# A graph network's first edge stage: two one-hot tensors made by comparisons with a scalar per partition, and the filter's bias added in PSUM in place

## The chip, the cores and the metric

One core of one Trainium2 chip runs the kernel as one program. The metric is device microseconds of that core; the kernel before has a median of 3396.71 us in 3 runs (3392.91 to 3405.16).

## What is computed

Four graph layers run one after the other on 3125 nodes with 128 features and 53125 edges, sorted by destination, each behind a layer norm and a ReLU, with a residual. The first layer is the one that matters here. For every edge a filter is made from its distance, multiplied with the source node's projected row and summed at the destination:

```python
rbf = jnp.exp(-(distances[:, None] - centers) ** 2 / (2.0 * width * width))
cut = 0.5 * (jnp.cos(jnp.pi * distances / CUTOFF) + 1.0) * (distances <= CUTOFF)
W = (jax.nn.silu(rbf @ fw1 + fb1) @ fw2 + fb2) * cut[:, None]
messages = (h[src] @ pw + pb) * W
agg = jax.ops.segment_sum(messages, dst, num_segments=num_atoms)
```

The second layer averages the sources' rows over the edges of a node, the third sums rows and edge attributes, the fourth is a gated network of four rounds. Everything is float32.

## The kernel before, in words

The stage in question is `edges_filter_and_counts` (L1680). It takes the edges in 104 groups of 512, each of T = 4 tiles of 128 edges. A group is one step of a pipeline; the engines' instruction streams are written out by hand, and every engine runs the same four steps (u = 0 to 3) as a round of a loop (`groups`, L85), 26 rounds in all. `At(r, u, n)` is the group n steps ahead; its `two` picks one of two buffers and its `slot` one of four. Semaphores order the engines. The helper `wait` (L78) drops waits for zero or less.

The work of one group:

- GpSimd gathers the 512 source rows from a table with four indirect DMAs (`gather_straight`, L1499, DMA at L1505), into a ring of four buffers; a buffer is free when the message product of four groups earlier is done (`s_msg`). SyncE loads distances and edge attributes.
- ScalarE squares and exponentiates distances (L1736, L1742), makes half of the hidden activation's input (`halves`, L1750), its tanh (L1757), and copies four blocks of counts out of PSUM (`kept`, L1764). In a step of group j its order is halves(j+2), kept(j, 0), tanh(j+2), kept(j, 1), squared(j+4), kept(j, 2), basis(j+4), kept(j, 3).
- TensorE, in a step of group j: `up(j+3)` (L1800), `count(j, 0)`, `count(j, 1)` (L1815, L1818), the sums of group j-1 (L1828 attributes times `onehot`, L1832 messages `filt` times `weighted`), `count(j, 2)`, `count(j, 3)`, and `down(j+2)` (L1808), which makes the filter of group j+2 into PSUM `ps_filt[j.two]`. That bank held the filter of group j, so `down` first waits (L1806) until VectorE has taken group j from it.
- VectorE, in a step of group j: `hot(j+1)` (L1868: `onehot`, 128 x 4 x 64, the place of each edge's destination in a window of 64 nodes), `coded(j+1)` (four `key` comparisons at L1884, `carry` at L1885, `low` at L1887: one-hots in bf16 from which TensorE makes a count matrix for the later layers), `hidden(j+2)` (L1861: finishes silu from ScalarE's tanh), `weigh(j+1)` (L1875: `onehot` times the cutoff), the bias addition (L1907: PSUM `ps_filt` plus bias into SBUF `filt`, signals `s_biased`), the message product (L1910: `filt` times gathered rows, in place, signals `s_msg`), and `add(j-2)` (L1897: adds the sums from PSUM at the group's window).

`key` is made by `tensor_scalar`, with a scalar per partition from `k.key`; `low`, `carry`, `onehot` and `weighted` by `tensor_tensor` with operands broadcast along one dimension.

Of the kernel before, what the change touches and what calls it, by code (L numbers as in the profile page):

```python
# [23 lines left out]
P = 128  # L24
N = 3125
W = 64
# [9 lines left out]
T = 4  # L36
# [4 lines left out]
U = 4  # L41
# [36 lines left out]
def wait(eng, sem, value):  # L78

    if isinstance(value, int) and value <= 0:  # L80
        return
    eng.wait_ge(sem, value)
# [62 lines left out]
def mat(k, i, n=1):  # L145
    return k.mats[:, i * P:(i + n) * P]
# [11 lines left out]
def wide(k, name, n=TC):  # L158

    i = WIDE[name]  # L160
    return k.wide[:, i * P:(i + 1) * P].unsqueeze(1).broadcast_to([P, n, P])
# [1518 lines left out]
def edges_filter_and_counts(nc, k):  # L1680

    with Tensors(nc, k, "e0") as t:
        rows = t.sb("rows", [P, U, T, P])
# [5 lines left out]
        filt = t.sb("filt", [P, 2, T, P])  # L1689
        onehot = t.sb("onehot", [P, U, T, W])  # L1690
        weighted = t.sb("weighted", [P, U, T, W])
        low = t.sb("low_onehot", [P, U, T, P], BF16)
# [3 lines left out]
        ps_filt = [t.ps(f"filt{i}") for i in range(2)]  # L1696
# [4 lines left out]
        s_sq, s_rbf, s_up, s_half, s_tanh, s_hid, s_down, s_biased, s_msg = (  # L1701
            t.sem(n) for n in ("sq", "rbf", "up", "half", "tanh", "hid", "down", "biased", "msg"))
        s_hot, s_weighted, s_code, s_tile, s_kept, s_sum, s_acc = (
            t.sem(n) for n in ("hot", "weighted", "code", "tile", "kept", "sum", "acc"))
# [3 lines left out]
        @block.gpsimd  # L1708
        def _(pool):
            gather_straight(pool, k, k.dram["t128"], rows, s_rows, s_msg)  # L1710
# [82 lines left out]
        @block.tensor  # L1793
        def _(pe):
            def up(j):
                if not j.exists:
                    return
                pe.wait_ge(s_rbf, j.g + 1)
                wait(pe, s_half, j.g - 1)
                pe.matmul(ps_hid[j.two][:], k.fw1[:], rbf[:, j.two, :], start=True, stop=True).then_inc(s_up, 1)  # L1800

            def down(j):
                if not j.exists:
                    return
                pe.wait_ge(s_hid, j.g + 1)
                wait(pe, s_biased, j.g - 1)  # L1806
                for q in range(T):
                    last = pe.matmul(ps_filt[j.two][:, q * P:(q + 1) * P], hid[:, j.two, q * P:(q + 1) * P], mat(k, MATS["fw2"]), start=True, stop=True)  # L1808
                last.then_inc(s_down, 1)

            def count(j, q, begins):

                pe.wait_ge(s_code, j.g + 1)
                wait(pe, s_kept, j.g * T + q - 1)
                last = pe.matmul(ps_count[q % 2][:, 0:KEYS], low[:, j.slot, q, :], key[:, j.two, q, :], start=True, stop=begins)  # L1815
                if not begins:
                    before, p = (j.slot, q - 1) if q else ((j.slot - 1) % U, T - 1)
                    last = pe.matmul(ps_count[q % 2][:, 0:NT], low[:, before, p, :], carry[:, before, p, :], start=False, stop=True)  # L1818
                last.then_inc(s_tile, 1)

            def sums(j):
                if not j.exists:
                    return
                pe.wait_ge(s_attr[j.slot], 16 * (j.round + 1))
                pe.wait_ge(s_hot, j.g + 1)
                wait(pe, s_acc, j.g - 1)
                for q in range(T):
                    pe.matmul(ps_sum[j.two][:, 0:W], attr[:, j.slot, q, :], onehot[:, j.slot, q, :], start=q == 0, stop=q == T - 1)  # L1828
                pe.wait_ge(s_weighted, j.g + 1)
                pe.wait_ge(s_msg, j.g + 1)  # L1830
                for q in range(T):
                    last = pe.matmul(ps_sum[j.two][:, W:2 * W], filt[:, j.two, q, :], weighted[:, j.slot, q, :], start=q == 0, stop=q == T - 1)  # L1832
                last.then_inc(s_sum, 1)

            warm(pe, k, ps_filt[0])
            up(At(0, 0))
            up(At(0, 1))
            down(At(0, 0))
            up(At(0, 2))
            down(At(0, 1))  # L1840

            def step(r, u):
                j = At(r, u)
                up(At(r, u, 3))
                count(j, 0, isinstance(r, int) and r == 0 and u == 0)
                count(j, 1, False)
                sums(At(r, u, -1))
                count(j, 2, False)
                count(j, 3, False)
                down(At(r, u, 2))  # L1850

            groups(pe, step)
            sums(At(R - 1, U - 1))

        @block.vector
        def _(dve):
            def hidden(j):
                if not j.exists:
                    return
                dve.wait_ge(s_tanh, j.g + 1)  # L1860
                dve.scalar_tensor_tensor(out=hid[:, j.two, :], in0=hid[:, j.two, :], scalar=1.0, in1=half[:, j.two, :],  # L1861
                                         op0=ALU.add, op1=ALU.mult).then_inc(s_hid, 1)

            def hot(j):
                if not j.exists:
                    return
                wait(dve, s_sum, j.g - U + 1)
                dve.tensor_tensor(onehot[:, j.slot], k.place[:, :, bass.ds(j.g, 1)].broadcast_to([P, T, W]),  # L1868
                                  k.iota[:].unsqueeze(1).broadcast_to([P, T, W]), ALU.is_equal).then_inc(s_hot, 1)

            def weigh(j):
                if not j.exists:
                    return
                dve.wait_ge(s_hot, j.g + 1)
                dve.tensor_tensor(weighted[:, j.slot], onehot[:, j.slot], k.cut[:, bass.ds(j.g * T, T)].unsqueeze(2).broadcast_to([P, T, W]),  # L1875
                                  ALU.mult).then_inc(s_weighted, 1)

            def coded(j):

                if not j.exists:  # L1880
                    return
                wait(dve, s_tile, (j.g - 1) * T)
                for q in range(T):
                    dve.tensor_scalar(key[:, j.two, q, :], k.codes[:], k.key[:, bass.ds(j.g * T + q, 1)], None, ALU.is_equal)  # L1884
                dve.tensor_tensor(carry[:, j.slot], k.carry[:, bass.ds(j.g * T, T)].unsqueeze(2).broadcast_to([P, T, NT]),  # L1885
                                  k.codes[:, 0:NT].unsqueeze(1).broadcast_to([P, T, NT]), ALU.is_equal)
                dve.tensor_tensor(low[:, j.slot], k.low[:, bass.ds(j.g * T, T)].unsqueeze(2).broadcast_to([P, T, P]),  # L1887
                                  k.codes[:, 0:P].unsqueeze(1).broadcast_to([P, T, P]), ALU.is_equal).then_inc(s_code, 1)

            def add(j):  # L1890
                if not j.exists:
                    return
                window = window_of(dve, k, j.g)
                dve.wait_ge(s_sum, j.g + 1)
                wait(dve, s_acc, j.g)
                acc = k.two[:, :, bass.ds(window, W)]
                dve.tensor_tensor(acc, acc, ps_sum[j.two][:, 0:2 * W].rearrange("p (a w) -> p a w", a=2), ALU.add).then_inc(s_acc, 1)  # L1897

            def step(r, u):
                j = At(r, u)  # L1900
                hot(At(r, u, 1))
                coded(At(r, u, 1))
                hidden(At(r, u, 2))
                weigh(At(r, u, 1))
                dve.wait_ge(s_down, j.g + 1)
                wait(dve, s_sum, j.g - 1)
                dve.tensor_tensor(filt[:, j.two], ps_filt[j.two][:].rearrange("p (q f) -> p q f", q=T), wide(k, "fb2"), ALU.add).then_inc(s_biased, 1)  # L1907
                dve.wait_ge(s_biased, j.g + 1)
                dve.wait_ge(s_rows[u], rows_count(k, j))
                dve.tensor_tensor(filt[:, j.two], filt[:, j.two], rows[:, u], ALU.mult).then_inc(s_msg, 1)  # L1910
                add(At(r, u, -behind))

            dve.memset(rbf[:], 0.0).then_inc(s_clear, 1)
            dve.memset(k.counts[:, N * NT:COUNTED], 0).then_inc(s_clear, 1)
            hot(At(0, 0))
            coded(At(0, 0))
            weigh(At(0, 0))
            hidden(At(0, 0))
            hidden(At(0, 1))
            groups(dve, step)  # L1920
            for u in range(U - behind, U):
                add(At(R - 1, u))
# [1225 lines left out]
```

## Time and profile before

| | |
|---|---|
| median of 3 runs | 3396.71 us (3392.91 to 3405.16) |
| the profiled execution | 3392.65 us, its span 3390.5 us |
| busy, share of the span | TensorE 86%, weight loads 72%, VectorE 68%, GpSimd 65%, ScalarE 48% |
| mean granted TensorE clock | 0.943 |
| the stage of the change | message products from 75.4 to 611.2 us, 104 of them |

Line numbers (L1907) are those of the kernel file, and the tensors of this stage begin with `e_in_`. Times of instructions are nanoseconds where a view says so and microseconds otherwise. An instruction's start in the timeline may lie before the end of the one ahead of it on the same engine: what an instruction occupies is the distance to the next start. PEld is TensorE's weight load, and a float32 product shows as two matmuls, so four products are "x8". "[0.57 <-DVE ...]" is the engine's idle time before an instruction and what ended it.

### The profile page before, as it was taken

The page shows a single profiled execution, that of the slowest core. Times are in us where ns is not written, and L with a number is a line of the kernel's source. Part 1 is how long each engine was busy: PE and PEld are TensorE (multiplying, and loading weights), DVE is VectorE, ACT ScalarE, POOL GpSimd, SP SyncE. Part 2 cuts the span into 40 slices and gives each one's busy share as a digit, 9 for nine tenths or more (in the row PEclk, how much of TensorE's full clock was granted, in tenths as well). Part 3 has the DMA queues.
Part 4 walks back from the last instruction along what each step waited for, and adds up shares of the span by engine and source line. Part 5 has one row for each costly group of instructions (what it writes and reads, how often), then busy time and mean ns, then how long its engine had stood idle before and what let it go on. Part 6 is the DMA issues. An engine that isn't in the chain of part 4 may idle for free. (4 is left out here: it accounts for less than half of the span.)

```text
span 3390.5 us, 76065 instructions
## 1 busy us (share of the span) xinstructions
PE 2907.5 (86%) x19027; PEld 2424.6 (72%) x19027; DVE 2297.8 (68%) x5290; ACT 1621.1 (48%) x2830; POOL 2216.4 (65%) x2173
## 2 busy tenths in 40 slices
PE   5888888699997988887799999988888887888885
PEld 3677666444455877877588888768878876888775
DVE  6999988663334555655677777767777776676676
ACT  4777777586653222222344444434333334444443
POOL 5777777232223777776477777467777756777775
PEclk9999999799997999999899999999999988888987
DMA  3444443000004767766699999788888868888884
GB/s 122 125 119 123 122 117 113 13 1 0 10 19 138 219 210 216 214 213 188 215 325 323 324 323 324 244 268 267 260 261 260 258 188 281 266 261 261 260 269 145
DMA packets 432233, 666.69 MB, mean 197 GB/s; under 512 B 70790, under 2 KB 206152, under 8 KB 431897
## 3 DMA queue, kind: packets, MB, share of 16 engines
q1 hardware_dynamic: 338970, 420.29, 37.1%
q0 software_dynamic: 93184, 245.50, 24.9%
q8 instruction: 31, 0.51, 0.1%
q14 instruction: 48, 0.39, 0.0%
HBM read 533.99 MB, written 131.53 MB: 196 GB/s over the span
## 5 line engine op out<-in xcount | busy, mean ns | idle before, releaser
L889 POOL DMA_INDIRECT g_in_rows<-t,g_in_idx x1664 | 1654.8, 994 | 669.8 <-issue 449.4
L2700 ACT ACTIVATE g_in_sig<-g_in_new 128x512 f32<-128x512 f32 x416 | 262.5, 631 | 1179.4 <-DVE g_in_new L2873 1168.6
L2744 PE MATMUL g_in_new<-g_in_dst_rows,g_in_onehot_t 128*128 128x256 f32 x1664 | 542.8, 409 | 85.0 <-ACT g_in_onehot_t L2687 78.0
L1505 POOL DMA_INDIRECT e_in_rows<-t,all_src x416 | 425.4, 1023 | 128.0 <-issue 125.6
L2873 DVE TENSOR_TENSOR g_in_new<-g_in_new,g_in_rows 128x512 f32<-128x512 f32 x416 | 286.1, 688 | 289.3 <-DMA g_in_rows<-t,g_in_idx 254.6
L963 PE MATMUL g_in_sum<-g_in_onehot,g_in_sig 128*128 128x64 f32 x3328 | 453.6, 281 | 0.0
L963 PE MATMUL g_in_sum<-g_in_onehot,g_in_gated 128*128 128x64 f32 x3328 | 431.0, 274 | 14.0 <-DVE gated_in_acc L990 14.0
L2747 PEld LDWEIGHTS g_in_new<-all_mats,g_in_e 128*128 128x128 f32 x2496 | 402.4, 203 | 38.7
L963 PEld LDWEIGHTS g_in_sum<-g_in_onehot,g_in_gated 128*128 128x128 f32 x3328 | 418.8, 197 | 14.8 <-DVE g_in_gated L2877 14.4
L963 PEld LDWEIGHTS g_in_sum<-g_in_onehot,g_in_sig 128*128 128x128 f32 x3328 | 418.8, 197 | 0.0
L2747 PE MATMUL g_in_new<-all_mats,g_in_e 128*128 128x128 f32 x2496 | 403.0, 287 | 0.0
L2744 PEld LDWEIGHTS g_in_new<-g_in_dst_rows,g_in_onehot_t 128*128 128x128 f32 x1664 | 273.0, 201 | 143.2 <-issue 87.1
L2877 DVE TENSOR_TENSOR g_in_gated<-g_in_sig,g_in_rows 128x512 f32<-128x512 f32 x416 | 295.0, 709 | 97.3 <-ACT g_in_sig L2700 83.9
L2678 ACT ACTIVATE g_in_relu<-g_in_new_in,layers_in_shift_edge,layers_in_scale_edge 128x512 f32<-128x512 f32 x416 | 324.0, 802 | 59.8 <-DMA g_in_dst_rows<-t_dst 59.0
L2771 PE MATMUL g_in_t<-all_ident,g_in_new 128*128 128x128 f32 x1248 | 197.9, 282 | 143.5 <-DVE g_in_new L2873 143.0
L944 DVE TENSOR_TENSOR g_in_onehot<-all_place,all_iota 128x256 f32<-128x256 f32 x416 | 173.6, 418 | 199.4 <-PE g_in_sum L963 193.4
L2036 POOL CAST e_in_moving<-counts_in_counts 128x1024 f32<-128x1024 uint8 (+1 forms) x49 | 88.9, 1815 | 286.8 <-PE e_in_sum L2050 238.9
L2771 PEld LDWEIGHTS g_in_t<-all_ident,g_in_new 128*128 128x128 f32 x1248 | 140.2, 142 | 173.0 <-DVE g_in_new L2873 137.2
L1764 ACT ACTIVATE counts_in_counts<-e_in_count 128x350 f32 x416 | 193.2, 464 | 132.2 <-PE e_in_count L1818 128.2
L2024 ACT ACTIVATE e_in_moving<-counts_in_counts 128x1024 f32<-128x1024 uint8 (+3 forms) x119 | 203.6, 1735 | 57.6 <-PE e_in_sum L2050 56.0
L2706 ACT ACTIVATE g_in_new_t<-g_in_t 128x512 f32<-128x512 f32 x312 | 184.3, 591 | 79.8 <-PE g_in_t L2771 69.3
L2848 DVE BATCH_NORM_STATS2 g_in_stat<-g_in_new_t 128x6 f32<-128x512 f32 x312 | 213.5, 684 | 0.0
(248 smaller groups left out, 4755.3 us busy)
## 6 DMA issues: line engine op xcount, KB each, us to landing
g_in_new_in<-new SPq DMA_DIRECT2D x416, 256.0 KB
new<-g_in_new_t SPq DMA_DIRECT2D x312, 256.0 KB
g_in_e_in<-in_attr_t SPq DMA_DIRECT2D x208, 256.0 KB
g_in_e_in<-e SPq DMA_DIRECT2D x208, 256.0 KB
e_in_attr<-in_attr SPq DMA_DIRECT2D x104, 256.0 KB
g_in_rows<-t,g_in_idx POOLq DMA_INDIRECT x1664
g_in_dst_rows<-t_dst SPq DMA_DIRECT2D x832, 32.0 KB
e<-g_in_e SPq DMA_DIRECT2D x104, 256.0 KB
```

Of the source, the lines that this page charges most:

```text
L889: pool.indirect_dma_start(out=rows[:, u, q, :], out_offset=None, in_=table, in_offset=bass.IndirectOffsetOnAxis(ap=idx[:, u * T + q:u * T ...
L963: last = pe.matmul(ps[:, a * W:(a + 1) * W], tile, self.onehot[:, slot, q, :], start=n == 0, stop=n == len(tiles) - 1)
L1505: pool.indirect_dma_start(out=rows[:, u, q, :], out_offset=None, in_=table, in_offset=bass.IndirectOffsetOnAxis(ap=k.src[:, g * T + q:g * ...
L2024: act.activation(self.moving[:, n % self.SLOTS, 0:of, 0:size(c)], part, ACT.Copy).then_inc(self.s_by_scalar, 1)
L2678: last = act.activation(out[:, j.two, :], values[:, j.slot, :], ACT.Relu, bias=k.shift_edge[:, l:l + 1], scale=k.scale_edge[:, l:l + 1])
L2700: act.activation(sig[:, j.two], new[:, j.two], ACT.Sigmoid).then_inc(s_sig, 1)
L2744: pe.matmul(ps_new[j.two][:, 2 * n * P:2 * (n + 1) * P], onehot_t[:, j.two, n * P:(n + 1) * P], dst_rows[:, j.slot, :], start=True, stop=F ...
L2747: last = pe.matmul(ps_new[j.two][:, q * P:(q + 1) * P], e[:, j.slot, q * P:(q + 1) * P], wC, start=False, stop=q == 2 * n + 1)
L2771: last = pe.transpose(ps_t[j.two][:, q * P:(q + 1) * P], new[:, j.two, q, :], k.ident[:])
L2848: dve.bn_stats(stat4[:, j.slot, :], new_t[:, j.slot, 0:ELAST if j.last else GE]).then_inc(s_bn, 1)
L2873: dve.tensor_tensor(new[:, j.two], edge_terms, rows[:, u, :, 0:P], ALU.add).then_inc(s_new, 1)
L2877: dve.tensor_tensor(gated[:, j.two], sig[:, j.two], rows[:, u, :, P:2 * P], ALU.mult).then_inc(s_gated, 1)
```

## The change

`low` and `weighted` are each made by four `tensor_scalar` instructions in place of one `tensor_tensor`. `weighted` no longer comes from `onehot` but from the comparison itself, followed by a multiplication with the cutoff, and it waits for its buffer (`s_sum`) instead of for `onehot` (`s_hot`). The bias is added in the PSUM bank in place; the message product reads the bank and writes `filt`. The wait for `filt` to be free (`s_sum`) moves behind the bias addition. `down` waits for the message product (`s_msg`) instead of the bias addition (`s_biased`).

```diff
@@ down, on TensorE
                 pe.wait_ge(s_hid, j.g + 1)
-                wait(pe, s_biased, j.g - 1)
+                wait(pe, s_msg, j.g - 1)
@@ weigh, on VectorE
-                dve.wait_ge(s_hot, j.g + 1)
-                dve.tensor_tensor(weighted[:, j.slot], onehot[:, j.slot], k.cut[:, bass.ds(j.g * T, T)].unsqueeze(2).broadcast_to([P, T, W]),
-                                  ALU.mult).then_inc(s_weighted, 1)
+                wait(dve, s_sum, j.g - U + 1)
+                for q in range(T):
+                    last = dve.tensor_scalar(weighted[:, j.slot, q, :], k.iota[:], k.place[:, q, bass.ds(j.g, 1)], k.cut[:, bass.ds(j.g * T + q, 1)],
+                                             ALU.is_equal, ALU.mult)
+                last.then_inc(s_weighted, 1)
@@ coded, on VectorE
-                dve.tensor_tensor(low[:, j.slot], k.low[:, bass.ds(j.g * T, T)].unsqueeze(2).broadcast_to([P, T, P]),
-                                  k.codes[:, 0:P].unsqueeze(1).broadcast_to([P, T, P]), ALU.is_equal).then_inc(s_code, 1)
+                for q in range(T):
+                    last = dve.tensor_scalar(low[:, j.slot, q, :], k.codes[:, 0:P], k.low[:, bass.ds(j.g * T + q, 1)], None, ALU.is_equal)
+                last.then_inc(s_code, 1)
@@ step, on VectorE
                 dve.wait_ge(s_down, j.g + 1)
+                bank = ps_filt[j.two][:].rearrange("p (q f) -> p q f", q=T)
+                dve.tensor_tensor(bank, bank, wide(k, "fb2"), ALU.add).then_inc(s_biased, 1)
+                dve.wait_ge(s_biased, j.g + 1)
                 wait(dve, s_sum, j.g - 1)
-                dve.tensor_tensor(filt[:, j.two], ps_filt[j.two][:].rearrange("p (q f) -> p q f", q=T), wide(k, "fb2"), ALU.add).then_inc(s_biased, 1)
-                dve.wait_ge(s_biased, j.g + 1)
                 dve.wait_ge(s_rows[u], rows_count(k, j))
-                dve.tensor_tensor(filt[:, j.two], filt[:, j.two], rows[:, u], ALU.mult).then_inc(s_msg, 1)
+                dve.tensor_tensor(filt[:, j.two], bank, rows[:, u], ALU.mult).then_inc(s_msg, 1)
```

## Rows read from the trace of the kernel before

**Rows 1.** Views of lines L1907, L1910: ns min/median/max, first and last start us.

```profile
L1907 DVE TENSOR_TENSOR e_in_filt<-e_in_filt,all_wide_rows x104: 677/683/691, 74.7 to 606.3; 128x512 f32<-128x512 f32 x104
...
L1910 DVE TENSOR_TENSOR e_in_filt<-e_in_filt,e_in_rows x104: 691/692/719, 75.4 to 611.2; 128x512 f32<-128x512 f32 x104
```

**Rows 2.** Busy time by stretch: PE, PEld, DVE, ACT, POOL busy (instructions), PEclk, DMA share, GB/s.

```profile
180.00:285.00 105.00, 92.43 (x705) 73.85 (x704) 95.06 (x246) 82.60 (x167) 80.32 (x81) 1.00 0.41 121
```

**Rows 3.** Waits from 55 to 615 us: us in total, times, longest us.

```profile
PE e_in_filt L1808 <- DVE e_in_filt L1907: 67.5, 102, 1.5
...
DVE e_in_hid L1861 <- ACT e_in_hid L1757: 19.9, 39, 7.2
```

**Rows 4.** Timeline from 303 to 309 us, one step: start us, us, instruction.

```profile
303.60 0.69 DVE L1907 TENSOR_TENSOR e_in_filt<-e_in_filt,all_wide_rows 128x512 f32<-128x512 f32 x1
...
304.32 0.69 DVE L1910 TENSOR_TENSOR e_in_filt<-e_in_filt,e_in_rows 128x512 f32<-128x512 f32 x1
...
304.43 1.13 PE L1808 MATMUL e_in_filt<-all_mats,e_in_hid 128*128 128x128 f32 x8 [0.57 <-DVE e_in_filt L1907]
...
305.40 1.02 PE L1800 MATMUL e_in_hid<-e_in_rbf,all_fw 128*128 128x512 f32 x2
...
306.26 0.31 PE L1815 MATMUL e_in_count<-e_in_key_onehot,e_in_low_onehot 128*128 128x350 bf16 x1
...
306.70 0.47 ACT L1764 ACTIVATE counts_in_counts<-e_in_count 128x350 f32 x1 [0.93 <-PE e_in_count L1818]
306.83 0.69 DVE L1887 TENSOR_TENSOR e_in_low_onehot<-all_low,all_codes 128x512 bf16<-128x512 f16 x1
307.06 0.62 ACT L1757 ACTIVATE e_in_hid<-e_in_half 128x512 f32<-128x512 f32 x1
...
307.71 0.69 DVE L1861 SCALAR_TENSOR_TENSOR e_in_hid<-e_in_hid,e_in_half 128x512 f32<-128x512 f32 x1 [0.20 <-ACT e_in_hid L1757]
...
308.32 0.42 DVE L1875 TENSOR_TENSOR e_in_weighted<-e_in_onehot,all_cut 128x256 f32<-128x256 f32 x1
...
308.66 0.68 DVE L1907 TENSOR_TENSOR e_in_filt<-e_in_filt,all_wide_rows 128x512 f32<-128x512 f32 x1
```

**Rows 5.** Timeline of VectorE from 317.3 to 319 us.

```profile
317.37 0.68 DVE L1887 TENSOR_TENSOR e_in_low_onehot<-all_low,all_codes 128x512 bf16<-128x512 f16 x1
317.97 0.69 DVE L1861 SCALAR_TENSOR_TENSOR e_in_hid<-e_in_hid,e_in_half 128x512 f32<-128x512 f32 x1
```

**Rows 6.** View of line L1505, the gathers: ns min/median/max, first and last start us.

```profile
L1505 POOL DMA_INDIRECT e_in_rows<-t,all_src x416: 940/945/2074, 56.6 to 607.6; - x139
```

**Rows 7.** Prices on VectorE: timeline at 25 us, line L299, groups by form.

```profile
25.32 0.15 DVE L313 TENSOR_SCALAR all_cols<-all_cols 128x1 f32<-128x1 f32 x1
25.39 0.14 DVE L314 TENSOR_SCALAR all_cols<-all_cols 128x1 f32<-128x1 f32 x1
...
L299 DVE TENSOR_SCALAR prep_step<-prep_step x1: 378/378/378, 21.3 to 21.3; 128x416 f32<-128x416 f32 x1
...
L1884 DVE TENSOR_SCALAR e_in_key_onehot<-all_codes,all_key 128x350 bf16<-128x350 f16 x416 | 102.3, 310 | 0.0
...
L2558 DVE TENSOR_TENSOR g_in_node_part<-gated_in_acc,g_in_node_near 128x128 f32<-128x128 f32 x92 | 26.2, 284 | 0.0
...
L2152 DVE SCALAR_TENSOR_TENSOR e_in_scaled<-e_in_out,e_in_rdeg,all_wide_rows 128x128 f32<-128x128 f32 x24 | 6.8, 344 | 22.3 <-PE e_in_out L2120 22.3
```

**Rows 8.** TensorE's timeline, 517 to 532 us; one stretch, columns as in group 2.

```profile
518.06 1.13 PE L1808 MATMUL e_in_filt<-all_mats,e_in_hid 128*128 128x128 f32 x8 [1.20 <-DVE e_in_filt L1907]
...
529.07 2.05 PE L1808 MATMUL e_in_filt<-all_mats,e_in_hid 128*128 128x128 f32 x8 [1.46 <-DVE e_in_filt L1907]
530.91 1.78 PE L1800 MATMUL e_in_hid<-e_in_rbf,all_fw 128*128 128x512 f32 x2
...
529.00:532.40 3.40, 3.33 (x10) 2.36 (x11) 2.97 (x9) 0.51 (x1) 2.48 (x4) 0.50 0.44 127
```

**Rows 9.** GpSimd's timeline from 203 to 205.5 us.

```profile
204.49 1.05 POOL L1505 DMA_INDIRECT e_in_rows<-t,all_src  x1 [0.30 <-issue]
```

## The prediction

> **What bounds the kernel now.** The change lies in the first edge stage, so I read the kernel there. The rows of the two lines that the change rewrites come first: the bias addition starts at 74.7 us for the first group and at 606.3 for the last, 104 in all, so one group (a "step" below) takes 531.6 / 103 = 5.16 us [rows 1]. The busy times by stretch come next: in an undisturbed stretch of 105 us VectorE is busy 95.06 us, TensorE 92.43, ScalarE 82.60 and GpSimd 80.32, at a granted clock of 1.00 [rows 2]. Nobody is idle for long and nobody is full, which points at a ring through several engines and not at one engine. The list of waits names its seam: TensorE waited 67.5 us, in 102 of 104 steps, in front of the second filter product (L1808) for VectorE's bias addition (L1907) [rows 3].
>
> The timeline closes the ring [rows 4]. Bias addition at 303.60; the product that may overwrite that kind of bank at 304.43 (0.83 later); the next up product 305.40 (0.97); the first count product 306.26 (0.86); ScalarE's first copy of counts 306.70 (0.44); its tanh 307.06 (0.36); VectorE's `hidden` 307.71 (0.65); `weigh` 308.32 (0.61); bias addition again 308.66 (0.34). The sum is 5.06 us, the whole step. The order in the code explains each link: `tanh` stands behind `kept(j, 0)` on ScalarE, `count` and `up` stand behind `down` on TensorE, and `down` waits for `s_biased`.
>
> Two other limits lie close. VectorE alone: `low` starts 306.83 and `hidden` 0.88 later, where an unhindered pair has 0.60 (317.37 to 317.97) [rows 4, 5]. VectorE itself would need 5.06 - 0.28 = 4.78 us. The difference to 5.06 is its own wait for tanh. GpSimd: its 416 gathers start from 56.6 to 607.6 us, 5.31 us per four [rows 6]. It starts a ring of buffers ahead and is caught up late in the stage; the last message product waits and starts only at 611.2, 4.9 us behind its bias addition [rows 1].
>
> **The change part by part.** I cost each edit by its place in that ring.
>
> *`down` waits for `s_msg` and not for `s_biased`.* This is the edit that counts. The bias goes into the bank in place, the multiplication with the gathered rows now reads the bank, and so the bank is free only after it. The multiplication starts 0.72 behind the bias addition (303.60 to 304.32) and lasts about as long (0.69 and 0.69) [rows 4]. So `down` starts 0.72 later, and behind it in TensorE's queue stand `up`, both first count products and through them `kept`, `tanh`, `hidden`. Nothing of the ring runs beside it. Cost: **+0.72 us** a step. TensorE's idle 0.57 in front of L1808 [rows 4] was no slack; it is the ring's own wait. In return, nothing is won: the wait for `s_sum`, now behind the bias addition, is for a sum one step older than the products that run just then, so it was satisfied before and cost nothing.
>
> *Bias written to PSUM, product read from it.* No row has VectorE writing PSUM. Bounds: with its input in PSUM the addition takes 0.683, and the product with both inputs in SBUF 0.692 [rows 1], so the side of an input hardly shows. I allow 0.06 either way for the output (the size of the price of one more operand, below) and take 0, nearest to these two rows.
>
> *`weigh` as four comparisons of 64 elements.* It lies in the ring, between `hidden` and the bias. Before: one instruction, 0.34 to the next start [rows 4]. A start-to-start time for a tiny TENSOR_SCALAR is 0.07 (25.32 to 25.39); an element costs (0.378 - 0.14) / 415, some 0.57 ns, so 64 cost 0.04: together just over 0.10, the lower bound, 0.42 for four [rows 7]. A scalar read per partition costs about 0.06 (0.344 with one against 0.284 without, 128 elements, though other operations) [rows 7], and this instruction has two. The upper bound is the `key` comparison of the same kind, 350 elements and one such scalar: it lasts 0.310, and instructions here start some 0.08 before the one ahead ends (`weigh` lasts 0.42 and occupies 0.34 [rows 4]), so 0.23, or 0.92 for four. I take 0.19 (0.10 plus one and a half of those scalars), nearer the `key` row because of its kind: 0.76 for four, **+0.42** (bounds +0.08 and +0.58). The dropped wait for `s_hot` is worth nothing, since `hot` stands ahead in the same queue with `coded` and `hidden` between; the new wait for `s_sum` repeats one that `hot` has passed.
>
> *`low` as four comparisons of 128.* By the same rows 0.19 each, 0.76 for 0.60: +0.16 (bounds -0.20 and +0.32). It stands before `hidden`, outside the ring. Its cover is VectorE's own slack. VectorE alone then needs 4.78 + 0.42 + 0.16 = 5.36 a step, against a ring of over 6, so it costs nothing; were the ring not there, it would cost those 0.16. TensorE needs `low` only one step later. The 0.10 by which the mean of 5.16 exceeds the ring of 5.06 is late gathers and the loop's own delay on VectorE; both fall under a ring of over 6, so I start from 5.06.
>
> By the Trainium skill, VectorE: DVE Perf Modes, its section on the TRN2 errata (58 + FD/Accel cycles at 0.96 GHz) both kinds would take an estimated 94 ns apiece, 0.38 for four. By that the `key` row would occupy 0.15; the trace has 0.23. With the page's figure and an unchanged clock the ring would be 5.82 and the time about 3460, still slower.
>
> *The clock.* TensorE's idle in front of `down` grows from 0.57 to 0.57 + 0.72 + 0.42 = 1.71 us in every step. In this stage `down` takes 1.13 and `up` 1.02 at a granted clock of 1.00 (2.4 GHz) [rows 2, 4]. After an idle stretch of 1.20 `down` still took 1.13; after one of 1.46 the granted clock stood at 0.50 (1.2 GHz), `down` took 2.05 and `up` 1.78 [rows 8]. Both lie in the ring, so such a fall costs up to 0.92 + 0.76 = 1.68 us. A slow stretch also fills the idle that brought it, so I bound the rate by one fall in two steps: 0 to 0.84 a step. I take half, **+0.40**.
>
> **Sum.** A step is 5.06 + 0.72 + 0.42 + 0.40 = 6.60. GpSimd's 5.31 is then below it, so its late waits go, and the last message product follows its bias directly. The last message ends at 74.7 + 103 x 6.60 + 0.72 + 0.69 = 755.9, against 611.2 + 0.69 = 611.9 before: +144.0. The rest of the kernel does not change. The profiled execution took 3392.65, so 3536.7; the median of the runs shown is 4.1 above that execution, so **3541 us**.
>
> **The rivals.**
>
> *The clock holds.* If idle stretches of 1.7 in steps that are otherwise dense don't lower it, the step is 6.20 and the last message ends at 714.7: +102.8, 3500. For it: one case of 1.46 is thin evidence. Against: the new idle is longer than that case, and it comes in every step. Chance 0.31. The lower bounds with it give 5.06 + 0.72 + 0.08 - 0.06 = 5.80 and 3458.
>
> *Gathers starve.* A gather that began beside the `key` comparisons took 1.05 where the median gather takes 0.945 [rows 6, 9]. The change has twelve such comparisons a step for four. If that price triples, GpSimd needs 5.31 + 0.22 = 5.53, hidden. Only if gathers stopped for the whole of the new eight (1.52 us) would GpSimd need 6.83 and bind: last gather 56.6 + 103.75 x 6.83 = 765, and with the 3.6 us from last gather to last product of now (607.6 to 611.2) about 3554. Chance 0.04. The Trainium skill, SBUF — State Buffer, "Who interferes with whom", says that VectorE in a two-port mode and GpSimd fully block each other, descriptors of its DMAs included; the 1.05 above shows far less than a full block by `key`.
>
> *Not slower.* TensorE's later wait would be harmless if the ring stayed under GpSimd's 5.31: then the gathers set the end as now, and the time is 3397. Its place is the wait at L1806. It decides where bias, message and `weigh` together add under 0.25 to the ring. Even the cheapest `weigh` leaves 0.72, so this needs a link in my ring that is no dependency. For it: only 19.9 us of waits for tanh are counted, in 39 steps [rows 3]. Against: the links add up to the step to 0.01. Chance 0.05, which includes that the new text isn't what runs (another path, or the comparisons in a form that saves VectorE much).
>
> **How the numbers follow.** The forecast has 0.60, the three rivals 0.31, 0.04 and 0.05. High end: `weigh` at 0.92, PSUM +0.06 and a fall in every second step give 7.26 and 3609; all three at once are unlikely, so I stop at 3590. Low end 3460, the clock's rival with its cheap bounds; that leaves about 0.15 out. A measurement of this kernel can tell about 0.5%, 17 us, from no change. Every case but the last is slower by over 60 us: slower 0.95; same 0.04, faster 0.01 from the last.
>
> **What would show it.** In the changed profile TensorE's wait in front of L1808 is for the message product and not the bias, 1.2 to 1.8 us in nearly every step; bias additions are 6.2 to 6.9 apart; each `weigh` comparison occupies about 0.19; waits for gathered rows are nearly gone; the granted clock shows falls inside the stage. It is wrong if steps stay near 5.1 to 5.3, if `down` starts before the message product ends, or if time is lost outside 60 to 760 us.

## The result, and the profile after

The changed kernel takes 3612.67 us (median of 4 runs, 3601.08 to 3615.38) against 3400.39 before (4 runs): the ratio is 1.0619 with an interval of 1.06 to 1.0637, slower, as forecast. But it is 71.7 us over the 3541 of the prediction and 22.7 above the upper end of its range. The ring held; the sum was too small, and more than half of what is missing lies in one term, the clock's. (The median of before was 3396.71 in the three runs that the prediction had.)

The busy line of the page after (its span is 3598.0 us):

```profile
PE 3006.3 (84%) x19027; PEld 2491.9 (69%) x19027; DVE 2375.2 (66%) x5914; ACT 1618.8 (45%) x2830; POOL 2192.1 (61%) x2173
```

Lines 1910 and 1914 (bias addition and message product) of the changed kernel answer to [rows 1]; columns as there:

```profile
L1910 DVE TENSOR_TENSOR e_in_filt<-e_in_filt,all_wide_rows x104: 687/694/890, 74.4 to 812.8; 128x512 f32<-128x512 f32 x104
...
L1914 DVE TENSOR_TENSOR e_in_filt<-e_in_filt,e_in_rows x104: 690/691/692, 75.4 to 813.5; 128x512 f32<-128x512 f32 x104
```

A step is now (812.8 - 74.4) / 103 = 7.17 us for 5.16. The last message product ends at 814.2 for 611.9, 202.3 us later; the two profiled executions differ by 3601.1 - 3392.7 = 208.4, so all but some 6 us is in this stage. The missing 71.7 us are thus 58.3 in the stage (202.3 for the 144.0 of the sum), some 6 behind it, and 7.5 because the median of the changed kernel lies 11.6 above its profiled execution (3612.67 - 3601.08), where the prediction added 4.1.

The waits from 55 to 840 us answer to [rows 3], and the stretch from 100 to 600 us to [rows 2]:

```profile
POOL e_in_rows L1505 <- DVE e_in_filt L1914: 244.7, 100, 3.8
...
PE e_in_filt L1808 <- DVE e_in_filt L1914: 166.2, 88, 2.5
DVE e_in_hid L1861 <- ACT e_in_hid L1757: 156.1, 104, 6.3
```

```profile
100.00:600.00 500.00, 386.12 (x2331) 302.19 (x2331) 373.26 (x1239) 272.61 (x549) 264.54 (x275) 0.82 0.30 86
```

TensorE waits for the message product, VectorE for tanh in all 104 steps, GpSimd for free buffers, and in the whole list no wait for gathered rows is left. Every engine is less busy than before, which is what a longer ring looks like. The granted clock of the stretch is 0.82.

The ring of an undisturbed step, in the timeline from 300 to 315 us, answers to [rows 4]:

```profile
307.79 1.13 PE L1808 MATMUL e_in_filt<-all_mats,e_in_hid 128*128 128x128 f32 x8 [2.04 <-DVE e_in_filt L1914]
...
308.75 1.02 PE L1800 MATMUL e_in_hid<-e_in_rbf,all_fw 128*128 128x512 f32 x2
...
309.61 0.31 PE L1815 MATMUL e_in_count<-e_in_key_onehot,e_in_low_onehot 128*128 128x350 bf16 x1
...
310.05 0.47 ACT L1764 ACTIVATE counts_in_counts<-e_in_count 128x350 f32 x1 [2.41 <-PE e_in_count L1818]
310.41 0.62 ACT L1757 ACTIVATE e_in_hid<-e_in_half 128x512 f32<-128x512 f32 x1
...
311.06 0.69 DVE L1861 SCALAR_TENSOR_TENSOR e_in_hid<-e_in_hid,e_in_half 128x512 f32<-128x512 f32 x1 [0.66 <-ACT e_in_hid L1757]
...
311.68 1.05 DVE L1876 TENSOR_SCALAR e_in_weighted<-all_iota,all_place,all_cut 128x64 f32<-128x64 f32 x4
...
312.57 0.75 DVE L1910 TENSOR_TENSOR e_in_filt<-e_in_filt,all_wide_rows 128x512 f32<-128x512 f32 x1
...
313.35 0.69 DVE L1914 TENSOR_TENSOR e_in_filt<-e_in_filt,e_in_rows 128x512 f32<-128x512 f32 x1
...
314.19 1.02 PE L1808 MATMUL e_in_filt<-all_mats,e_in_hid 128*128 128x128 f32 x7 [1.91 <-DVE e_in_filt L1914]
```

From `down` (307.79) to `down` (314.19) are 6.40 us. The links from `down` to `weigh` are those of [rows 4] to 0.01: 0.96, 0.86, 0.44, 0.36, 0.65, 0.62. New are `weigh` at 0.89 (311.68 to 312.57) for 0.34, and the message product between bias and `down` (0.78 and 0.84). In other undisturbed steps bias to message product takes 0.73 and the step 6.34; the first step of a round takes 6.54. One step earlier the same two products ran slowly, after 1.91 us of idle:

```profile
299.89 2.04 PE L1808 MATMUL e_in_filt<-all_mats,e_in_hid 128*128 128x128 f32 x8 [1.91 <-DVE e_in_filt L1914]
...
301.73 1.52 PE L1800 MATMUL e_in_hid<-e_in_rbf,all_fw 128*128 128x512 f32 x2
```

That step took 7.90 from `down` to `down`.

### The profile page after: what moved, and what is told of

Read it like the earlier page. It is cut to its first block and busy times, and to the rows that moved or that the text cites. A ratio compares the mean times of both kernels' runs of the same rounds, so it can differ in the third digit from the quotient of the medians.

```text
span 3598.0 us, 77163 instructions
## 1 busy us (share of the span) xinstructions
PE 3006.3 (84%) x19027; PEld 2491.9 (69%) x19027; DVE 2375.2 (66%) x5914; ACT 1618.8 (45%) x2830; POOL 2192.1 (61%) x2173
## 5 line engine op out<-in xcount | busy, mean ns | idle before, releaser
L1505 POOL DMA_INDIRECT e_in_rows<-t,all_src x416 | 400.4, 962 | 342.9 <-DVE e_in_filt L1914 244.7
L963 PE MATMUL g_in_sum<-g_in_onehot,g_in_sig 128*128 128x64 f32 x3328 | 445.0, 277 | 0.0
L963 PEld LDWEIGHTS g_in_sum<-g_in_onehot,g_in_sig 128*128 128x128 f32 x3328 | 410.4, 194 | 0.0
L1808 PE MATMUL e_in_filt<-all_mats,e_in_hid 128*128 128x128 f32 x832 | 164.4, 360 | 167.9 <-DVE e_in_filt L1914 166.2
L1808 PEld LDWEIGHTS e_in_filt<-all_mats,e_in_hid 128*128 128x128 f32 x832 | 142.8, 259 | 188.6 <-issue 183.2
```

The source lines that it names most:

```text
L963: last = pe.matmul(ps[:, a * W:(a + 1) * W], tile, self.onehot[:, slot, q, :], start=n == 0, stop=n == len(tiles) - 1)
L1505: pool.indirect_dma_start(out=rows[:, u, q, :], out_offset=None, in_=table, in_offset=bass.IndirectOffsetOnAxis(ap=k.src[:, g * T + q:g * ...
```

## The experiments

Twelve kernels ran, in three groups of four; each is compared with the kernel before on its own chip (medians 3400.0, 3399.2 and 3394.7). I kept two theories apart: that the ring through TensorE, ScalarE and VectorE sets the step, lowered further by TensorE's clock; and that the new instructions or their contention cost the time wherever they stand.

**The wait alone.** The kernel before with one line changed:

```diff
-                wait(pe, s_biased, j.g - 1)
+                wait(pe, s_msg, j.g - 1)
```

> The kernel before, with nothing but the second filter product waiting for the message product instead of the bias addition. Ring theory: the step is the old ring plus the 0.72 us from bias start to message start, 5.78 us for 5.16; the idle time in front of L1808 is 1.29, about that after which the clock held before, so the clock holds and the time is about 3400 + 103 x 0.62 - 4 = 3460. If such an idle already lowers the clock, up to 3500. Rival (the time goes to writing PSUM or to the comparisons, and the wait has slack): 3400, steps near 5.1.

Measured: 3521.52, ratio 1.0357 (1.0336 to 1.0379). A later wait and nothing else costs 121 us. Undisturbed steps take 5.78, to the hundredth as worked out, but the mean is 6.30, and the clock did fall, which brings the time over the 3500 that I had allowed for it:

```profile
100.00:600.00 500.00, 398.10 (x2669) 306.43 (x2668) 375.58 (x940) 312.52 (x629) 312.01 (x313) 0.90 0.33 98
```

**Bias in place and the wait, without the comparisons.** `low` and `weighted` as before.

> The changed kernel with low and weighted made as before; only the bias in PSUM in place and the later wait are left. Ring theory: a step of 5.06 + 0.79 (bias start to message start as measured after the change) = 5.85, so about 3467 with the clock at full speed; idle in front of L1808 about 1.36, so falls of the clock are possible and would bring it up to 3510. Rival (PSUM written by VectorE is the costly part): far over the run with the wait alone, by more than the 7 us that 0.07 us a step makes.

Measured: 3540.72, ratio 1.0413 (1.0391 to 1.0434), 19 over the wait alone. Undisturbed steps take 5.79 and those at the top of a round 5.98, where the wait alone has 5.78 and 5.88; the mean is 6.60. Writing PSUM costs about 0.01 a step; the wait for `s_sum` that now stands between bias and message adds 0.10 once a round. These make some 4 of the 19. The rest goes with a lower clock (0.86 for 0.90 from 100 to 600 us), and the time is 31 over the 3510 that I had as the upper end.

**The comparisons alone.** Bias and wait as before.

> The kernel before with low and weighted made by comparisons with a scalar per partition, bias and wait as before. Ring theory: weighted lies in the ring and takes 0.89 for 0.34, so a step of 5.61, idle 1.12 in front of L1808, clock holds, about 3400 + 103 x 0.45 - 4 = 3443. Rival (more VectorE work is hidden under the gathers, since these take 5.31 a step): 3400 to 3420. Rival (contention of the eight comparisons with the gathers): gathers well over 1.0 us each.

Measured: 3456.72, ratio 1.0159 (1.0139 to 1.0179). Undisturbed steps are 5.61 as worked out, but that agreement is partly luck: VectorE doesn't idle before `hidden` in any of them, so it needs as much by itself as the ring does, and this run alone doesn't tell the two apart. The mean is 5.80: the first step of a round is bound by VectorE, at 5.81, and the clock fell twelve times. I had looked at the common idle stretch, 1.12, but a round's first step has a longer one, and eight of the twelve falls come right after one of those, of 1.32 to 1.39; one comes after 1.12 and three after 0.99 to 1.06, in steps behind a slow one. Most of the stretches of 1.32 bring no fall. The three parts cost 121, 19 and 57, together 197 of the 212; the other 15 come with all of them together, or lie in the noise of the four measurements.

**TensorE's idle time filled.** In the changed kernel, ahead of the wait:

```diff
                 pe.wait_ge(s_hid, j.g + 1)
+                for _ in range(2 if filled else 0):
+                    pe.matmul(ps_sum[1 - j.two][:, P:CH], mat(k, 0), k.mats[:, 0:CH - P], start=True, stop=True)
                 wait(pe, s_msg, j.g - 1)
```

> The changed kernel, with two products of no use (128x384 each, into columns of a sum bank that nobody reads) in TensorE's idle time before its wait for the message product, except in the first and last round. They take about 1.3 of the 1.9 us of idle. Clock theory: the granted clock stays at 1.00 in the stage, the step is 6.40 for 7.17 and the time 3613 - 78 = 3535, although TensorE does more. Rival (the slow steps have another cause than the clock): 3613 or more.

Measured: 3528.32, ratio 1.0371 (1.0351 to 1.039): 84 us less with more work. The same stretch:

```profile
100.00:600.00 500.00, 459.40 (x2955) 330.61 (x2954) 426.37 (x1395) 309.29 (x623) 300.19 (x311) 1.00 0.32 97
```

The clock reads 1.00 and the mean step is 6.40. So of the 7.17, 0.77 are the clock. The filling moves the ring a little by itself: from message product to `down` is 0.75 for 0.84, and the bias addition lasts 0.76 for 0.71 on average. These nearly cancel, and the undisturbed steps of the changed kernel without it, 6.34 to 6.41 and 6.54 once a round, average 6.4 too.

**The same filling for the wait alone**, one product for two, into the bank that the next up product overwrites, behind a wait for `halves`, which reads that bank (`s_half`).

> The kernel before with the second filter product waiting for the message product, and one product of no use (128x384, into the bank that the next up product overwrites) in TensorE's idle time before that wait. The wait alone gave steps of 5.78 where undisturbed and 6.30 on average, 3522. Clock theory: with 0.65 of the 1.29 idle filled the clock stays at full speed in the stage, steps 5.78 to 5.9 on average, 3465 to 3475. Rival: 3522 or more.

Measured: 3450.76, ratio 1.0177 (1.015 to 1.0203), against another chip's 3522 without the filling; steps 5.72 at the median and 5.69 on average, clock 1.00. In ratios, 1.0357 becomes 1.0177. That is 14 us under the lower end that I expected: the steps lie 0.06 under the ring's 5.78, because the filling shortens the link from message product to `down` here too (0.75 for 0.84). So some 6 of the 71 us won are that and not the clock.

**Cutting the ring at ScalarE.** In the changed kernel tanh goes ahead of the first copy of counts:

```diff
                 halves(At(r, u, 2))
-                kept(j, 0)
                 tanh(At(r, u, 2))
+                kept(j, 0)
```

> The changed kernel with one swap on ScalarE: tanh(j+2) ahead of kept(j, 0), so that tanh no longer stands behind the first count product. Ring theory: the ring is cut between TensorE and tanh; what is left is VectorE alone, 4.78 + 0.55 for weighted + 0.05 for low + 0.07 for bias and message = 5.45, some 5.5 with the loop, idle of TensorE about 1.0 and the clock at full speed: 3400 + 103 x 0.34 - 2 = 3433 for 3613, with no operation less. Rival (the time is lost to the new instructions themselves or to contention, wherever they stand): 3550 or more.

Measured: 3458.39, ratio 1.0171 (1.015 to 1.0192). One swap, no operation less, takes back 154 of the 212 us. It is 25 above my figure: only a few steps at the start take 5.47, the common one takes 5.59 (the addition of the sums starts 0.90 behind the message product for 0.78) and the first of a round 5.81; the mean is 5.73, and some of it is clock (0.95 from 100 to 600 us), as the next run shows.

**The same with TensorE's idle time filled**, by one product, as for the wait alone.

> The changed kernel with tanh(j+2) ahead of kept(j, 0) and one product of no use in TensorE's idle time. The swap alone gave steps of 5.47 to 5.6 where undisturbed, 5.73 on average, 3458. Clock theory: the clock holds and steps are 5.6 on average: 3445. Rival: the longer steps there come from VectorE or from gathers, 3458 or more.

Measured: 3445.15, ratio 1.0152 (1.013 to 1.0174), mean step 5.62, clock 1.00. The step falls by 0.11, 11 us in the stage; in the ratios, 1.0171 and 1.0152 on two chips, the intervals overlap.

**`weigh` ahead of `hidden`.** The same instructions in another order, so that `weigh` lies in VectorE's wait for tanh.

```diff
-                hidden(At(r, u, 2))
                 weigh(At(r, u, 1))
+                hidden(At(r, u, 2))
```

> The changed kernel with weigh(j+1) issued before hidden(j+2) on VectorE instead of after it. Ring theory: the same instructions, but the 0.89 us of weigh then lies in VectorE's wait for tanh and no longer in the ring: 6.40 - 0.89 = 5.51, just over VectorE's own 5.45, the clock at full speed: about 3437. Rival (the price of the four comparisons counts wherever they stand): 3600.

Measured: 3469.73, ratio 1.0211 (1.019 to 1.0231). 143 us come back by moving the four comparisons, so what counts is their place in the queue. The mean step is 5.86, again with falls of the clock (0.95 from 100 to 600 us), which is why it is 33 over what I worked out for full speed.

**One scalar for two.** `k.cut[...]` becomes the constant 0.5: the kernel leaves out the cutoff per edge.

> The changed kernel with weighted made by the comparison with place and a multiplication with the constant 0.5: the cutoff per edge is left out, so each of the four instructions reads one scalar per partition for two. If each such scalar costs 0.06, each occupies 0.165 for 0.222, so weigh 0.66 for 0.89 and undisturbed steps of 6.17 for 6.40; if the second is free, nothing changes. The whole time depends on where the clock falls and is between 3540 and 3600.

One run: 3604.76, 5 over the upper end that I expected and within the spread of the changed kernel (3601.08 to 3615.38). Its line 1876, and that of the changed kernel:

```profile
L1876 DVE TENSOR_SCALAR e_in_weighted<-all_iota,all_place x416: 240/247/492, 59.9 to 812.3; 128x64 f32<-128x64 f32 x139
```

```profile
L1876 DVE TENSOR_SCALAR e_in_weighted<-all_iota,all_place,all_cut x416: 300/308/573, 59.1 to 810.8; 128x64 f32<-128x64 f32 x139
```

The second scalar costs 0.061 an instruction, and undisturbed steps shrink from 6.34 to 6.14 or 6.15, a few to 6.10. Yet the mean stays at 7.17: the granted clock from 100 to 600 us is 0.79 instead of 0.82. Here the saving in the ring was lost to the clock whole, in the one run there is.

**Is it the ring or the gathers that bound the kernel before?** The same swap on ScalarE, in the kernel before:

> The kernel before with the same swap on ScalarE. Ring theory: the ring of 5.06 is cut and VectorE alone needs 4.8, but GpSimd's gathers take 5.31 a step and set the end of the stage: 3400, within 5 us; message products then wait for gathered rows in most steps. Rival (the ring and not the gathers set the time before): 3375 to 3385.

Measured: 3457.43, ratio 1.0161 (1.0139 to 1.0183). Both theories missed: cutting the ring made it slower by 58 us. VectorE does run its steps in 4.75 where nothing holds it, but the gathers became slow. Line 1505 of this kernel, to be read beside [rows 6]:

```profile
L1505 POOL DMA_INDIRECT e_in_rows<-t,all_src x416: 940/986/2071, 55.6 to 665.2; - x139
```

Four gathers now take 5.88 for 5.31, VectorE waits 87 us for rows, and in those waits TensorE idles and its clock falls (0.88 from 100 to 600 us). The timeline shows what holds a gather:

```profile
299.92 0.68 DVE L1887 TENSOR_TENSOR e_in_low_onehot<-all_low,all_codes 128x512 bf16<-128x512 f16 x1
...
300.51 1.85 POOL L1505 DMA_INDIRECT e_in_rows<-t,all_src  x1 [0.30 <-issue]
300.52 0.68 DVE L1861 SCALAR_TENSOR_TENSOR e_in_hid<-e_in_hid,e_in_half 128x512 f32<-128x512 f32 x1
...
301.12 0.41 DVE L1875 TENSOR_TENSOR e_in_weighted<-e_in_onehot,all_cut 128x256 f32<-128x256 f32 x1
...
302.66 0.94 POOL L1505 DMA_INDIRECT e_in_rows<-t,all_src  x1 [0.30 <-issue]
```

The gather that begins as `low` ends is 0.91 longer than the next, and `hidden` and `weigh`, which follow without a gap and have both inputs in SBUF, end 1.02 after its start. Where VectorE waits for tanh between `low` and `hidden`, as the ring makes it do, there is a gap. By the Trainium skill, SBUF — State Buffer, "Who interferes with whom", an instruction of VectorE with two SBUF inputs contends with one of GpSimd that reads SBUF; the 1.85 for 0.94 agrees. The same section infers that `tensor_tensor` leaves a DMA's descriptor generation alone; the gathers here speak against that, as 31 of the 77 that begin during `low` in the kernel before last over 1.2. No run moved an operand out of SBUF, so the cause is read from timelines and from `low`'s form, below.

**`low` alone by comparisons**, in the kernel before.

> The kernel before with low alone made by four comparisons. My prediction priced this at nothing, as low is outside the ring; its price on VectorE is now known as 0.65 for 0.60. But in the trace of before the 77 gathers that start during low last 1.22 us on average and up to 2.07, and after the change the 27 that start during its comparisons last 0.95. Gather theory: GpSimd gets back some 20 us, falls behind no more, the late rows at the stage's end go, steps stay at 5.06 to 5.24 up to the end: 8 to 10 us less, about 3390. Ring theory without that: 3400, within 3.

Measured: 3388.14 in 12 runs against 3394.67, ratio 0.9986 (0.9972 to 1.0). Its gathers:

```profile
L1505 POOL DMA_INDIRECT e_in_rows<-t,all_src x416: 940/946/1133, 56.2 to 585.2; - x139
```

No gather is over 1.13 now for 2.07, four take 5.10 for 5.31, the late rows are gone and the steps average 5.05 to the end; the last message product starts at 595.2 for 611.2. Of these 16 us the next stage's first product sees 12.5 (605.4 for 617.9) and the profiled execution 7 (3385.60 for 3392.65); where the others go behind the stage is open. The median gain is 6.5 us, with an interval that ends at no gain, so the gain in time isn't clear of the noise. It is the only part of the change that doesn't cost.

**`low` by comparisons with tanh first.**

> The kernel before with low by comparisons and tanh(j+2) ahead of kept(j, 0). If long gathers come from low alone, GpSimd needs about 5.1 a step and VectorE 4.9: 3385 to 3395, where the swap without low's change gave 3457. If other instructions of VectorE block gathers as low does, gathers stay long (over 1.1 on average) and the time stays over 3430.

Measured: 3453.72, ratio 1.0176 (1.0152 to 1.0199). Gathers last 1.17 on average, so it is the second branch: `low` is not the only one that holds them. 62 of the 86 that start during its comparisons are over 1.2 us, when `hidden` and `weigh` follow at once. Without a gap on VectorE, `low`'s new form doesn't help.

## Why the prediction was right and where it was wrong

*The ring, and the wait as the edit that counts.* Right. The wait alone gives steps of 5.78 = 5.06 + 0.72, and cutting the ring in either of two places takes back 143 to 154 of 212 us. TensorE's wait, 1.2 to 1.8 us by the prediction, is 1.9 on average (166.2 in 88).

*The clock: 0 to 0.84 a step, half taken.* This is the step that failed. It measured 0.77 (7.17 to 6.40, by filling the idle time), near its upper bound and not in its middle. About every second `down` ran slowly (51 of 104 last over 1.25 us), which is the rate that I had as the bound. The 0.37 left out make 0.37 x 103 = 38 us, the largest part of the 58 by which the last message product ended later than worked out (814.2 for 755.9). There was no row for the rate of the falls, only one for the price of one, and "half of the bound" was a guess with the look of a calculation. Its rival, that the clock holds, is refuted; and the length of idle that leaves the clock alone, which I read from three rows, is no fixed number: with the comparisons alone it fell once after 1.12, where [rows 8] have 1.20 without a fall.

*`weigh`: +0.42.* The mechanism and the place were right, the size 0.13 too small: each comparison occupies 0.222, not 0.19. I charged two scalars as one and a half; the one-scalar run shows 0.06 for the second in full. The estimate of 0.094 worked out beside it lies further off. 14 us.

*Bias in PSUM and product from it: 0.* 0.07 on average over the 0.72 of the sum, just past its bound of 0.06: 0.01 in every step for PSUM as written; 0.10 once a round that was there before (0.82 for 0.72 in a round's first step) and that I left out; another 0.10 there (0.92) for the wait for `s_sum` in its new place, the only other edit at that point, which I had called free because it never blocks; and the rest in steps where the addition lasts longer (up to 0.890 for 0.691), whose cause no run separates. 7 us. The three terms make 59 us, which covers the 58.

*`low`: nothing.* Its price is 0.65 for 0.60 and is hidden, as said: with `low` alone the steps stay at 5.05. VectorE's own need was put too low, though, at 5.36; with the ring cut it is 5.59, and 5.81 in a round's first step. That cost nothing under a ring of over 6. But I looked only at VectorE's queue. [Rows 6] showed gathers up to 2.07 beside a median of 0.945, and I didn't ask beside which instruction they began: in the trace of before, 31 of the 35 that last over 1.2 began during `low`.

*The range.* All of its unknowns came out above their middle. They are not independent, as a longer ring also means longer idle, so this was likelier than I took it for. The bounds gave 3609; I cut it to 3590. The measured 3612.67 lies over both, though the step of 7.17 is under the 7.26 of the bounds: the range had no room for what lies behind the stage (6 us) or between the profiled execution and the median (7.5).

*The other rivals.* Gathers were not starved: their mean fell from 1.02 to 0.96. "Not slower" is refuted. What the prediction would have shown it by was right for the wait's releaser, the vanished waits for rows and the falls of the clock; bias additions are 6.34 to 8.38 apart, wider than the 6.2 to 6.9 named.

*Left open.* Some 6 us of the profiled difference lie behind the stage. Four of them come from where I put its end: from the last message product's end to the next stage's first product are 6.0 us before and 9.9 after, but from the last bias addition 11.6 and 11.3. So the stage is 206.5 longer by its bias additions, and the sum gave back 4 us for a late last product that had delayed nothing by as much. The others are not explained; runs of one kernel differ by as much. What decides whether a given idle stretch brings a fall wasn't settled.

## What to carry to other kernels

Before moving a wait, write down the ring through all engines, link by link: if the links add up to the step, each later release costs its full length, however idle the engines look. And a longer ring makes TensorE idle longer: where its clock may fall, show the time at the upper bound too, and test it by filling the idle time with useless products. Four per-partition comparisons of 64 weren't cheaper here than one broadcast operation (0.89 us for 0.34), but their place in the queue mattered more than their price. And see beside which instructions long gathers begin.

## What the runs showed of the hardware

- A TENSOR_SCALAR of 64 elements lasts 0.247 us with one scalar per partition and 0.308 with two: 0.061 for the second.
- The granted clock of TensorE was 0.82 on average in a stage whose idle stretches were some 1.9 us in steps of 6.4, so it stood at half (1.2 GHz) for 36% of the time, by its two levels. With the comparisons alone it fell now and then after 1.32 and once after 1.12. Two useless products a step kept it at 2.4 GHz and made the kernel 84 us faster.
- Making the undisturbed step 0.2 us shorter left the mean step at 7.17, with a granted clock of 0.79 for 0.82 (one run).
- A gather's issue on GpSimd takes 0.94 us alone and up to 2.07 beside unbroken VectorE instructions with both inputs in SBUF. A kernel whose VectorE was rid of its waits for tanh lost 58 us to that and to the lower clock that came with it (0.88).
